# Order of maxima, projections and weight loads in an attention and expert kernel

### What does this kernel compute?

```python
h = gamma * (relu(win @ W.T + b) - mean) * rsqrt(var + EPS) + beta       # 371 rows a batch, 256 wide
qkv = layernorm(h) @ attn_W + attn_b                                     # q, k, v for 16 heads
scores = where(key <= query, k @ q.T / 4, -10000)
prob = softmax(scores, axis=keys)
h = h + (prob.T @ v) @ out_W + out_b
x = layernorm(h)
top_w, top_idx = top_k(softmax(x @ gate_w.T), 4)                         # weights are normed to sum 1
h = h + sum(top_w * expert(x)) + shared(x)   # expert(x) = (silu(x @ w1.T) * (x @ w3.T)) @ w2.T
```

### What does the change do?

- Before, step s computed all 16 maxima of batch s+1. Now maxima run 11 heads ahead of the exponentials: with head h of step s come the maxima of head h+11, counted on into the next batch. In step -1 the first batch's maxima start at head 9, so the second batch's convolution, norm and first projections stand ahead of them in the lists.
- The first half's maxima of a batch are split and transposed at heads 13 and 14 of the step before, the second half's at heads 5 and 6 of its own step.
- Weights are loaded in another order. The scaling of the query weights moves from VectorE to ScalarE, which also lays the columns out by dimension first and head second; so the rows of the scratch are 8 heads x 384 columns long for each dimension, and a half of the stacks takes 9 transfers in place of 12. The clearing of V and the fold of the bias come later in the lists.
- In the last step, slots stand beside the heads from head 6 on, and TIGHT falls from 24 to 20. The first eight row loads are issued at the start of that step.

```diff
-N_WEIGHTS = 4
+Q_RUNS = [(3, 0, 0), (2, 1, 3 * HS), (1, 2, 5 * HS)]
+K_RUNS = [(3, 0), (2, 3 * HS), (1, 5 * HS)]
+LOADS = sum(copies for copies, _, _ in Q_RUNS) + len(K_RUNS)
+N_WEIGHTS = 2
-TIGHT = 24
+FIRST_BESIDE = 6
+AFTER_HEADS = H - FIRST_BESIDE
+TIGHT = AFTER_HEADS + 10
+LEAD = 11
+FIRST_MAXIMA = H + NT + 1 - LEAD
...
+        def ahead(s, h):
+            return divmod(H * s + h + LEAD, H)
...
+        def stack_rows(stack, row, many, half):
+            return stack[row:row + many, half * HH:(half + 1) * HH, :].rearrange("r h t -> r (h t)")
+        def scratch_rows(half, qk, part, many):
+            return qk_scratch[half, qk, part:part + many].rearrange("a (d h) t -> (a d) (h t)", h=HH)
...
-            for dst, src in ((wqkv, wqkv_d), (qkb, qkb_d)):
-                sp.dma_start(dst[:], src).then_inc(const_in, 16)
             sp.dma_start(vec[:].rearrange("p a d -> p (a d)"), vec_d.partition_broadcast(128)).then_inc(vec_in, 16)
+            sp.dma_start(wqkv[:], wqkv_d).then_inc(wqkv_in, 16)
+            for d in range(HS):
+                sp.dma_start(qkb[HH * d:HH * (d + 1)], qkb_d[bass.ds(d, HH, step=HS)]).then_inc(wqkv_in, 16)
...
+                if s == B - 1:
+                    for i in range(2):
+                        sp.wait_ge(shared_sent[i], 16 * NT * (B // 2 - 1))
+                    sp.wait_ge(ex_ready, H * (B - 1))
+                    sp.wait_ge(masked, H * (B - 1))
+                    for j in range(DEEP):
+                        load_slot(j)
+                if X:
+                    send_maxima(s, 1)
+                if M and not F:
+                    send_maxima(m, 0)
                 for half in range(2):
                     if F:
...
-                        for qk, (stack, part) in enumerate(((Qs, Q_PART), (Ks, K_PART))):
-                            for c in range(len(part)):
-                                sp.dma_start(stack[p][HS * c:HS * (c + 1), half * HH:(half + 1) * HH, 0:T],
-                                             qk_scratch[half, qk, part[c]].rearrange("(h d) t -> d h t", d=HS)
-                                             ).then_inc(stack_in[half], 16)
+                        for copies, part, row in Q_RUNS:
+                            for c in range(copies):
+                                sp.dma_start(stack_rows(Qs[p], row + HS * c, HS, half),
+                                             scratch_rows(half, 0, part, 1)).then_inc(stack_in[half], 16)
+                        for parts, row in K_RUNS:
+                            sp.dma_start(stack_rows(Ks[p], row, HS * parts, half),
+                                         scratch_rows(half, 1, 0, parts)).then_inc(stack_in[half], 16)
+                    if M and F and half == (0 if X else 1):
+                        send_maxima(m, 0)
...
@@ TensorE, the heads of a step @@
-                    if F and not M and h == 5:
-                        fold_bias()
-                    if M:
-                        maxima_scores_a(h)
                     if X:
                         exp_scores(h)
-                    if M:
-                        maxima_scores_b(h)
+                        if ahead(s, h)[0] < B:
+                            maxima_scores(*ahead(s, h))
+                    if s == -1 and h >= FIRST_MAXIMA:
+                        maxima_scores(0, h - FIRST_MAXIMA)
...
-                    if M and h == 9:
-                        transpose_maxima(0)
+                    if X and h == H - LEAD + 1:
+                        transpose_maxima(s, 1)
+                    if X and M and h == H - LEAD + HH + 1:
+                        transpose_maxima(m, 0)
...
-                    if beside and h >= 2:
-                        slot(h - 2)
+                    if beside and h >= FIRST_BESIDE:
+                        slot(h - FIRST_BESIDE)
...
@@ ScalarE, ahead of the first step's heads @@
+                    act.wait_ge(wqkv_in, 16 * (1 + HS))
+                    for c in range(KC):
+                        for qk in range(2):
+                            nc.scalar.activation(wqk[:, c, qk, :].rearrange("p (a d h) -> p a d h", a=2, d=HS),
+                                                 wqkv[:, c, qk, :].rearrange("p (a h d) -> p a d h", a=2, d=HS), ACT.Copy,
+                                                 scale=1.0 if qk else HS ** -0.5)
...
@@ VectorE, ahead of the steps @@
-            dve.wait_ge(const_in, 16 * N_WEIGHTS)
-            nc.vector.tensor_scalar(wqkv[:, :, 0, :], wqkv[:, :, 0, :], HS ** -0.5, None, ALU.mult)
...
-            for p in range(2):
-                nc.vector.memset(V[p][:], 0.0).then_inc(dve_const, 1)
@@ VectorE, the heads of a step @@
+                    if F and not M and h == 9:
+                        clear_values()
+                    if X and h == H - LEAD:
+                        split_maxima(s, 1)
+                    if X and M and h == H - LEAD + HH:
+                        split_maxima(m, 0)
+                    if X and ahead(s, h)[0] < B:
+                        maxima(*ahead(s, h))
+                    if s == -1 and h >= FIRST_MAXIMA:
+                        maxima(0, h - FIRST_MAXIMA)
...
```

More of the change, by code:

```diff
@@ L88, in work_plan @@
     for s in range(-2, B):
-        n = sum(stages(s)[stage] for _, _, stage in WORK) % 2
-        for name, k, stage in WORK:
+        units = FIRST_WORK if s < 0 else WORK
+        n = sum(stages(s)[stage] for _, _, stage in units) % 2
+        for name, k, stage in units:
             if stages(s)[stage]:
@@ L271, in build @@
         ott_ready, out_ready = sem("ott_ready"), sem("out_ready")
-        ln2_chain, rstd2_ready, n2_ready, shared_sent = sem("ln2_chain"), sem("rstd2_ready"), sem("n2_ready"), sem("shared_sent")
+        ln2_chain, rstd2_ready, n2_ready = sem("ln2_chain"), sem("rstd2_ready"), sem("n2_ready")
+        shared_sent = [sem(f"shared_sent{i}") for i in range(2)]
         resid_ready, waited = sem("resid_ready"), sem("waited")
@@ L389, in store_rows @@
[L389 to L397, removed]
@@ L398, in _, with send_maxima @@
-            steps(sp, step)
+            def send_maxima(b, half):
+                sp.wait_ge(evac["mt"], 2 * b + half + 1)
+                for i in range(PARTS):
+                    sp.dma_start(Qs[b % 2][SROWS + i:SROWS + i + 1, half * HH:(half + 1) * HH, 0:T],
+                                 nmT[i * HH:(i + 1) * HH, 0:T]).then_inc(nmax_in[half], 16)
             slot_regs = [sp.alloc_register(f"row{u}") for u in range(DEEP)]
             region_regs = [sp.alloc_register(f"region{e}") for e in range(E)]
-            sp.wait_ge(pad_sent, 16)
@@ L421, in load_slot, with step @@
                 sp.dma_start(rows[:, u, :], expert_rows[bass.ds(row, 128)]).then_inc(rows_in[u], 16)
+            def step(s, p, F, M, X, R):
+                f, m = s + 2, s + 1
+                if s == B - 2:
+                    sp.wait_ge(v_mm_ready, NT * B)
+                    sp.wait_ge(parts_ready, 4 * B)
+                    sp.wait_ge(resid_ready, NT * B)
+                    for half in range(2):
+                        sp.wait_ge(qk_stored[half], 16 * B)
+                    for c in range(KC):
+                        sp.dma_start(w13[:, c], w13_d[:, c]).then_inc(w_in, 16)
+                if s == B - 1:
[9 more added lines that the diff above has]
+                    send_maxima(m, 0)
+                for half in range(2):
+                    if F:
+                        if f == 0:
+                            sp.wait_ge(pads_ready, 1)
+                        wait_apart(sp, parts_ready, 4 * f + 2 * half + 2)
+                        wait_apart(sp, stack_in[half], 16 * LOADS * f)
+                        sp.dma_start(qk_scratch[half].rearrange("q a p t -> p q a t"),
+                                     qkp[:, :, :, half, :]).then_inc(qk_stored[half], 16)
+                        if X:
+                            wait_apart(sp, ex_ready, H * s + (half + 1) * HH)
+                        wait_apart(sp, qk_stored[half], 16 * (f + 1))
+                        for copies, part, row in Q_RUNS:
[7 more added lines that the diff above has]
+                        send_maxima(m, 0)
+                if s == 0:
+                    sp.dma_start(w2[:], w2_d).then_inc(w_in, 16)
+                if R and s < B - 1:
+                    store_rows(s - 1)
@@ new lines, in store_rows @@
+            def store_rows(b):
+                sp.wait_ge(n2_ready, NT * (b + 1))
+                for t in range(NT):
+                    row = 128 * (NT * b + t)
+                    sp.dma_start(expert_rows[row:row + 128, 0:D], n2s[b % 2][:, t, 0:D]).then_inc(shared_sent[b % 2], 16)
+            sp.wait_ge(pad_const, 5)
+            sp.dma_start(expert_rows[NE * REGION:NE * REGION + 128], padding[:]).then_inc(pad_sent, 16)
+            sp.dma_start(results[TOPK * B * T:], padding[0:TOPK * (128 - ROWS[-1]), 0:D]).then_inc(tail_sent, 16)
@@ L423, in pad_region @@
+            steps(sp, step)
             def pad_region(e):
```

(124 more changed lines are left out.)

73 lines of the change are left out of this document (20 added, 53 removed).

### What does the profiler show before the change?

How to read it: one execution, slowest core, us unless ns; L and a number is a source line. 1 busy time by engine, 2 the same in 40 slices (tenths; PEclk the granted TensorE clock), 3 DMA queues, 4 the chain that set the end, 5 groups by cost and what they waited for, 6 DMA issues and landing times.

```text
span 771.8 us, 14272 instructions
## 1 busy us (share of the span) xinstructions
PE 609.1 (79%) x4020; PEld 438.3 (57%) x4020; DVE 516.9 (67%) x1823; ACT 309.1 (40%) x622; POOL 414.9 (54%) x643
## 2 busy tenths in 40 slices
PE   3738599998999989989887687697888999999100
PEld 3425265665756657566544454576776888888100
DVE  2418467697686977968767423374866788888595
ACT  0301236354363544634443499732433344444000
POOL 3403154353975948759565344337577535566475
PEclk9859789999899999999998799998999999999655
DMA  4092752937629376294695421225495535553595
GB/s 154 30 133 28 129 61 52 135 123 130 131 78 158 84 130 135 72 147 102 108 203 223 131 66 54 77 77 157 141 284 170 170 114 154 148 166 102 199 411 201
DMA packets 87660, 103.54 MB, mean 134 GB/s; under 512 B 14200, under 2 KB 77639, under 8 KB 87201
## 3 DMA queue, kind: packets, MB, share of 16 engines
q1 hardware_dynamic: 70833, 73.01, 40.8%
q0 software_dynamic: 11840, 24.98, 10.1%
q10 hardware_dynamic: 4912, 4.65, 2.1%
HBM read 59.57 MB, written 44.63 MB: 135 GB/s over the span
## 4 chain that ended last, share of the span: by engine, by line
PE 35%; POOL 21%; DMA 16%; issue 7%; DVE 7%; ACT 7%; SPq 5%; POOLq 0%; DVEq 0%; ACTq 0%
PE ex L783 11%; POOL expert_rows L1431 8%; PE pv L797 6%; DMA Ks<-qk_scratch 6%; SPq L381 4%; DMA qk_scratch<-qkp 4%; POOL P L1442 3%; PE work L591 3%; PE work L769 3%; POOL total L1530 3%; DMA results<-scaled,place_i 3%; POOL P L1445 2%; ACT L966 2%; PE pv L575 2%; PE work L612 2%
## 5 line engine op out<-in xcount | busy, mean ns | idle before, releaser
L1516 POOL DMA_INDIRECT results<-scaled,place_i x108 | 106.6, 987 | 72.2 <-issue 48.4
L848 ACT ACTIVATE P<-ex 128x742 f32<-128x742 f32 x128 | 100.9, 788 | 70.0 <-PE ex L563 66.6
L783 PE MATMUL ex<-w,rowsT 128*128 (+1 forms) x432 | 113.2, 385 | 1.6 <-issue 0.9
L1431 POOL DMA_INDIRECT expert_rows<-n,row_i x96 | 101.4, 1056 | 20.5 <-issue 18.7
L1442 POOL TENSOR_SCALAR_AFFINE_SELECT P<-P 128x256 f32<-128x256 f32 x128 | 52.5, 410 | 96.4 <-ACT P L848 95.6
L1094 DVE TENSOR_REDUCE nmax<-mx 128x1 f32<-128x371 f32 x128 | 68.5, 535 | 35.5 <-PE mx L542 35.3
L797 PE MATMUL pv<-w,hiddenT 128*128 (+1 forms) x264 | 81.0, 390 | 0.0
L959 ACT ACTIVATE rowsT<-work 128x256 f32<-128x256 f32 x132 | 50.6, 384 | 72.7 <-PE work L769 71.7
L783 PEld LDWEIGHTS ex<-w,rowsT 128*128 128x128 f32 x432 | 74.8, 193 | 8.6 <-issue 2.8
L1293 DVE COPY hiddenT<-mx 128x128 f32<-128x128 f32 x132 | 38.4, 291 | 44.8 <-PE mx L791 44.4
L591 PE MATMUL work<-convw,xT 128*128 128x256 f32 (+1 forms) x240 | 61.8, 410 | 7.2 <-DVE u L1102 7.2
(11 more groups left out here) (207 smaller groups left out, 1386.9 us busy)
## 6 DMA issues: line engine op xcount, KB each, us to landing
rows<-expert_rows SPq DMA_DIRECT2D x108, 134.5 KB, 2.2
yc<-results SPq DMA_DIRECT2D x24, 512.0 KB, 11.3
qk_scratch<-qkp SPq DMA_DIRECT2D x16, 556.5 KB, 5.1
Qs<-qk_scratch SPq DMA_DIRECT2D x96, 92.8 KB, 3.7
Ks<-qk_scratch SPq DMA_DIRECT2D x96, 92.8 KB, 5.4
w<-w_in SPq DMA_DIRECT2D x3, 2176.0 KB, 11.4
expert_rows<-n SPq DMA_DIRECT2D x24, 128.0 KB
rows<-expert_rows SPq DMA_DIRECT2D x24, 128.0 KB, 2.7
```

The costliest lines, as they stand in the source:

```text
L783: mm = pe.matmul(hid_place(j), rowsT[:, j % 2, 128 * c:128 * (c + 1)], w13[:, c, bass.ds(expert[n], 1), :].rearrange("p a h -> p (a h)") i ...
L848: nc.scalar.activation(P[:, h % 8, :, :], ex[:, :, 0:T], ACT.Exp).then_inc(exp_done, 1)
L1431: nc.gpsimd.indirect_dma_start(out=expert_rows, out_offset=bass.IndirectOffsetOnAxis(ap=row_i[0:ROWS[t], n:n + 1], axis=0), in_=n2[0:ROWS[ ...
L1516: nc.gpsimd.indirect_dma_start(out=results, out_offset=bass.IndirectOffsetOnAxis(ap=place_i[:, u:u + 1], axis=0), in_=scaled[:, u, :], in_ ...
```

### What were the times without the change?

| what | value |
|---|---|
| time, median of 3 runs | 777.82 us (777.02 to 778.25) |
| the profiled execution | 773.58 us, span 771.8 us |
| TensorE matmul busy | 609.1 us, 79% of the span |
| VectorE busy | 516.9 us, 67% |
| GpSimd busy | 414.9 us, 54% |
| ScalarE busy | 309.1 us, 40% |
| mean granted clock of TensorE | 0.913 of full speed |

### What happened to the run time?

New time over old: 1.0755, so slower.

The changed kernel takes 834.94 us (median of 10 runs, 831.81 to 843.04) beside 776.8 us for the kernel before on the same chip: a ratio of 1.0755, 95% interval 1.0716 to 1.0794; the ratio leaves out one slow run of each kernel. The change makes the kernel slower by 58 us. The profiled execution took 834.18 us, its span is 832.4 us, and the mean granted clock fell from 0.913 to 0.87.

The account below looks back on a forecast made before the run. The prediction took TensorE to bound the kernel's middle and ScalarE the last attention step. Start 18, steady steps 3 and last attention step 8 summed to 29 us less, 777.8 to 749 us, between 735 and 765.

Parts of the forecast that it names:

- The start: Before the first exponential: later clears, projections in a wait and 11 maxima instead of 16 bring exponentials from near 95 to 72 us.
- The last attention step: ScalarE bounds it; fewer slots beside heads and early row loads, less the slots' return in the tail, net 8 us less.
- the forecast 13: Last attention step, ten slots beside heads in place of 14: 10 us less table loads, about 3 us less other ScalarE work.
- the forecast 15: Last attention step: 10 us less table loads, about 3 us less other ScalarE work, about 2 us from early row loads.
- the five deferred heads of maxima: Maxima no longer computed before the first exponential come back at about 1.1 us each, 5 us; start net 18 us less.
- the slots that moved there: Four slots return in the tail behind the last attention step at 1.8 us each, 7 us more.
- The steady steps: Stacks no longer hold a step's start, but second-half maxima have only about two heads' time; net 3 us less over six steps.
- the rival that the prediction named: Head 8 waits some 4 us for maxima, step's start for those behind stack loads; 8 times 6 us, about 797 us; slower 0.04.

### Why was the prediction wrong?

The main cause, shown by taking it away: the change put three new waits of 1.7 to 3.1 us into a steady step of TensorE, 35.6 us in all, and near most of them TensorE ran for some microseconds at half clock. Steps 0 to 5, six of the eight steps with attention, became 81.5 us longer, 39.8 us of it idle time and 41.7 us the same matmuls at a lower clock. With the three waits removed and the rest of the change kept, these steps became 64.6 us shorter, and the kernel took 768.55 us, 0.9877 of the kernel before.

- **The start, forecast 23 us earlier.** Right in kind, too large: the exponentials start 15.8 us earlier, at 79.9 us and not at 72. TensorE had nothing left to do there for 12.6 us while the first maxima, transposed and copied by 65.4 us, stood behind the second batch's stack loads on their queue and were sent at 74.3 us.
- **The last attention step, forecast 8 us less.** Near in its sum, 6.2 us less with all that stands behind it, but by luck. Slots are blocks of expert work, and four fewer of them stand between the exponentials: ScalarE has 8 fewer table loads and 12.0 us less work there, close to the forecast 13. But with ScalarE busy for only 40.0 of 52.2 us, the step lost 4.4 us and not the forecast 15 (beside which 5 us had been added for the five deferred heads of maxima, which run there); what stands behind it lost 1.8 us where the prediction added 7 for the slots that moved there. The sum holds two misses of opposite sign, and no run takes this part by itself.
- **The steady steps, forecast 3 us less in all.** This is the step that failed: these steps took 81.5 us more. The prediction took a step to be full of matmuls (45 of 49 us), so that moving work within it could change little. That a step was full was a property of the order: in steps 0 to 5 of the kernel before, nothing that TensorE came to was late by more than about 1.2 us. The change broke that in three places, and only one of them was weighed.
- **The second half's maxima.** The maxima of heads 8 to 15 are negated and sent back for the exponentials' matmuls. That they would be late at head 8 was part of the rival that the prediction named: 4 us a step there and 2 us at a step's start, eight times, and 797 us as its result. At the start of steps 1 to 5 no such wait came. The wait at head 8 measured 1.7 to 2.3 us in steps 0 to 5, but two small waits just ahead of it (1.1 and 0.7 us in the step that was read) and the half clock that lasted from these to some 4.7 us behind it made it dear. Splitting and transposing these maxima one head earlier, with the lead of 11 heads by which maxima run ahead of exponentials kept, brought the kernel from 834.94 to 801.41 us. So the lead itself was not at fault, but the one head that was missing for the way over VectorE, TensorE, ScalarE and a transfer.
- **The ranks' bank.** Not seen. Two of the banks that TensorE writes to are dealt in turn by a list, and the change put the first half's maxima between the ranks of the routing and the third group of weighted values in that list. The third group then fell on the bank of the ranks and waited up to 2.7 us for VectorE to empty it. Swapping the two names in the list brought 15 us, to 819.9 us.
- **The frames.** Not seen. The load of the next batch's input frames is issued at the same place as before, but the second half's stacks of queries and keys are now loaded ahead of it; its median landing went from 3.4 to 5.4 us, and TensorE waited 2.0 to 3.1 us in steps 1 to 5. With the stacks held until the frames were in, the kernel took 806.07 us; with the frames loaded ten heads of 16 earlier, 798.58 us.
- **The clock.** The prediction priced a wait at its length. With the stacks held until the frames were in, and TensorE's list untouched, 11.5 us of idle time less came with 15.4 us of busy time less. One microsecond of these waits cost about (11.5 + 15.4) / 11.5 = 2.3 us.

The Trainium skill, "TensorE: Matmul & The Clock Gate", section "A second HAM failure mode: psum-queue depth-cycling", says of a kernel that cycles through PSUM banks that frequent short idle times between groups of matmuls make the clock swing between its two levels. The traces here agree in kind: the granted clock of steps 0 to 5 was 0.98 before, 0.85 after, and 0.96 with the waits removed.

What stays open: with all three waits removed, steps 0 to 5 still take 16.9 us more than before the change (308.7 for 291.8 us), and the part of this that the shorter lead costs was not measured. That any wait of a given length lowers the clock is not shown either: a wait of 1.0 us put into the kernel before left it at 1.00 in the steady step that was read, and the time at 0.9991 of before. In the kernel before itself, a wait of 1.22 us in step 0 was followed by a clock of 1.00, and one of 1.19 us in step 2 by 0.50 for 4 us.

### What carries over to other kernels?

When work is moved in a list that keeps TensorE full, look up for each moved piece what it now stands behind: on its queue of transfers, in the turn of its banks, and in the chain that must be done before it is read. A new wait of 2 us in each step may cost more than twice its length, as it did here (2.3 us for each microsecond), when matmuls beside it run at half clock; so count waits ahead of microseconds saved. Where a change with a plausible gain comes out slower, compare idle and busy time of the same stretch before and after: the same matmuls with more busy time point to the clock, and the waits just ahead of the slow stretches are the first to take away.

### What was not expected of the hardware?

The half clock came not only behind waits of 2.0 to 3.1 us but also behind two of 1.14 and 0.73 us close together, and in the kernel before once behind a single one of 1.19 us. It lasted most of 4 us behind the wait for the frames (0.59 granted from 266.8 to 271.0 us) and from 285.2 to 294.3 us around that for the maxima (0.50 in each window read there). The load of the frames, 187.5 KB on ScalarE's queue, landed in a median of 2.4 us when the second half's stack loads were held back until it was in, and in 5.4 us in the kernel after, where in the steady steps it comes right behind seven to nine of them that were issued on SyncE's queue.
